# Two of a batch's transpositions taken from TensorE: 32x32 blocks on VectorE, moved into place over DRAM

**Profiler page.** How to read it: one execution, slowest core, us unless ns; L and a number is a source line. 1 busy time by engine, 2 the same in 40 slices (tenths; PEclk the granted TensorE clock), 3 DMA queues, 4 the chain that set the end, 5 groups by cost and what they waited for, 6 DMA issues and landing times.

```text
span 938.5 us, 20794 instructions
## 1 busy us (share of the span) xinstructions
PE 898.4 (96%) x6628; PEld 851.5 (91%) x6628; DVE 760.1 (81%) x3209; ACT 694.3 (74%) x1606; POOL 590.9 (63%) x709
## 2 busy tenths in 40 slices
PE   6689999999999999999999999999999999999974
PEld 4688999999999999999999999999999999999863
DVE  5568888898888888988888898888889888888762
ACT  3557778788777878877778888777778877777642
POOL 2345576666767776666676666667676676776532
PEclk9889999999999999999999999999999999999986
DMA  7101111110111111101111110011111011100000
GB/s 260 46 1 35 36 46 47 45 46 15 34 46 45 47 46 47 28 31 35 46 46 46 46 46 13 35 46 46 46 47 46 18 34 42 35 24 12 13 12 22
DMA packets 20668, 38.91 MB, mean 41 GB/s; under 512 B 2641, under 2 KB 3153, under 8 KB 20561
## 3 DMA queue, kind: packets, MB, share of 16 engines
q1 hardware_dynamic: 20560, 37.60, 12.9%
HBM read 29.21 MB, written 8.39 MB: 40 GB/s over the span
## 4 chain that ended last, share of the span: by engine, by line
PE 91%; DVE 3%; ACT 2%; POOL 1%; issue 1%; DMA 1%; SPq 1%; POOLq 0%; ACTq 0%; DVEq 0%
PE bank L382 86%; PE bank L408 3%; PE bank L401 2%; DMA b_half<-in_b 1%; DVE norm_bn L887 0%; DVE t L1149 0%; POOL al L1326 0%; POOL all L1295 0%; POOL z3l L1295 0%; ACT bank L770 0%; DVE sxl L906 0%; SPq L338 0%; ACT x L659 0%; DVE bank L1251 0%; DVE w3l L906 0%
## 5 line engine op out<-in xcount | busy, mean ns | idle before, releaser
L1306 POOL TENSOR_TENSOR norm_va<-norm_mv,eps_ln 128x2 f32<-128x2 f32 x96 | 33.1, 357 | 154.9 <-DVE norm_mv L894 154.8
L659 ACT ACTIVATE x<-t,norm_shift,norm_rstd 128x256 f32<-128x256 f32 x128 | 70.0, 594 | 28.1 <-DVE norm_shift L901 26.2
L1313 POOL TENSOR_TENSOR norm_rstd<-norm_va,root 128x2 f32<-128x2 f32 x128 | 88.2, 696 | 3.0
L906 DVE TENSOR_TENSOR zl<-bank,zh 128x256 fp32r<-128x256 f32 x64 | 27.1, 425 | 64.5 <-ACT t L659 64.3
L382 PE MATMUL bank<-w3h,x3th 128*128 128x258 f32 (+1 forms) x256 | 73.0, 367 | 1.8 <-DVE y L1258 1.8
L1295 POOL TENSOR_TENSOR all<-al,alh 128x512 fp32r<-128x512 f32 x32 | 41.5, 1298 | 45.3 <-ACT alh L659 45.3
L382 PE MATMUL bank<-w3h,x3tl 128*128 128x258 f32 (+1 forms) x256 | 67.2, 344 | 0.0
L382 PE MATMUL bank<-w3l,x3th 128*128 128x258 f32 (+1 forms) x256 | 67.0, 343 | 0.0
L659 ACT ACTIVATE x<-qv,norm_shift,norm_rstd 128x256 f32<-128x256 f32 x64 | 35.0, 594 | 41.9 <-DVE norm_shift L901 41.9
L1326 POOL TENSOR_TENSOR al<-al,at 128x512 f32<-128x512 f32 x32 | 41.7, 1304 | 36.4 <-DVE al L1224 36.4
L770 ACT ACTIVATE bank<-bank,cols 128x256 f32<-128x256 f32 x128 | 51.6, 442 | 16.9 <-PE bank L382 16.9
(11 more groups left out here) (204 smaller groups left out, 3590.4 us busy)
## 6 DMA issues: line engine op xcount, KB each, us to landing
xm<-in_xm SPq DMA_DIRECT2D x32, 257.0 KB, 2.7
xt<-in_xt SPq DMA_DIRECT2D x32, 256.0 KB, 3.7
at<-in_at SPq DMA_DIRECT2D x32, 256.0 KB, 3.0
out<-xo SPq DMA_DIRECT2D x32, 256.0 KB, 3.2
w_raw<-in_w SPq DMA_DIRECT2D x1, 768.0 KB, 7.1
x<-in_w_l SPq DMA_DIRECT2D x1, 512.0 KB, 3.5
w_raw<-in_w SPq DMA_DIRECT2D x1, 512.0 KB, 5.3
xo<-in_w SPq DMA_DIRECT2D x1, 512.0 KB, 5.2
```

The costliest lines, as they stand in the source:

```text
L659: return nc.scalar.activation(out, src, ACT.Identity, **kw)
L906: return v.tensor_tensor(out, whole, f(high), ALU.subtract)
L1306: g.tensor_tensor(norms[n].va[:, :], norms[n].var, (eps_quarter if n == 1 else eps_ln)[:, :], ALU.add).then_inc(norms[n].s_va.sem, 1)
L1313: g.tensor_tensor(norms[n].rs[:, :], norms[n].var if n == HIDDEN else norms[n].va[:, :], root[:, :], ALU.pow).then_inc(norms[n].s_rs.sem, 1)
```

**Starting point.**

- time, median of 2 runs: 939.02 us (938.65 to 939.39)
- the profiled execution's own time: 940.25 us
- its span: 938.5 us
- mean granted TensorE clock: 0.979 of full speed
- PE busy: 898.4 us, 96%
- DVE busy: 760.1 us, 81%
- ACT busy: 694.3 us, 74%
- POOL busy: 590.9 us, 63%
- DMA engines busy, mean; moved: 13%; 38.91 MB
- chain of work that ended last: PE 91% of the span, DVE 3%, ACT 2%
- of it, the transpositions of x2 and x3 (line 408): 3%

**Computes.**

```python
# x (32, 256, 256), adj (32, 256, 256), both float32; F = 256
x = layernorm(x + L0(x, adj))       # graph layer: relu([x, adj@x / deg] @ W0.T)             -> x1
x = layernorm(x + L1(x, adj))       # two hypergraph convolutions, 256 -> 512 -> 256         -> x2
x = layernorm(x + L2(x, adj, mask)) # below                                                  -> x3
x = layernorm(x + L3(x, adj))       # below                                                  -> out

def L2(X, adj, mask):
    q, k = split(X @ Wqk); v = X @ Wv                   # X = x2, columns: all of Wqk and Wv
    w = mask / sqrt(256) * sum(q * (adj @ (k * mask)), -1)
    return softmax(w)[:, :, None] * v

def L3(X, A):
    Xw = X @ Wv + bv                                    # X = x3
    e = leaky_relu(Xw @ aw[:d] (row) + Xw @ aw[d:] (column) + ab)
    T = A * exp(e); T = T / rowsum(T)
    return relu(X @ Wk[0] + (T @ X) @ Wk[1] + (T @ T @ X) @ Wk[2] + biases)
```

**Patch.** For batches 3 to 29 `l2_tr` and `l3_tr` do nothing. VectorE transposes each 32x32 block of x2 and x3 in two instructions per tensor (`blocks`: 128x256 each, strided output), SyncE writes the result to a DRAM scratch (one transfer of 256 KB) and, once that has landed, reads it back in four transfers, one for each 32 partitions, which puts the blocks in their transposed places (`move_blocks`). ScalarE takes the high part from that tile in SBUF in place of PSUM, and GpSimd, in place of VectorE, subtracts for the low part (`l2_moved_low`, `l3_moved_low`). Batches 0 to 2, 30 and 31 go over TensorE as before. The stage lists of all five engines have another order, and some stages another skew. The raw w2 weights share the space of the new x3 tiles. The diff, cut to its core:

```diff
+BLK = 32
+Q = P // BLK
+TR_FIRST, TR_LAST = 3, 2
...
+    def by_pe(self, back=0):
+
+        return not TR_FIRST <= self.c - back < B - TR_LAST
+
+    def turns(self, by_pe):
+
+        return sum(self.by_pe(n) == by_pe for n in range(self.c + 1))
...
+        x2b, x2t = sb("x2b", [P, Q, KF, KN, BLK]), sb("x2t", [P, Q, KF, KN, BLK])
...
+        x3bt = sb("x3bt", [P, 2, Q, KF, KN, BLK])
+        x3b, x3t = x3bt[:, 0, :, :, :, :], x3bt[:, 1, :, :, :, :]
...
+        def scratch(name):
+            return nc.dram_tensor(name, (2, P, Q, KF * KN * BLK), F32, kind="Internal").ap()
+
+        x2s, x3s = scratch("x2_blocks"), scratch("x3_blocks")
+
+        def moved(tile):
+
+            return tile.rearrange("p k (m a j) -> p a k m j", a=Q, j=BLK)
...
-            steps_of(sp, [(load_x, 0), (load_adj, 1), (store, 6)], {None: (load_w0,), load_adj: (load_ident, load_w1_w2, load_l2, load_l3)})
+            def move_blocks(dst, src, scratch, written, moved_in, b):
+
+                n, k = b.turns(False), b.slot(2)
+                sp.dma_start(scratch[k, :, :, :], src.rearrange("p q k m j -> p q (k m j)")).then_inc(written, 16)
+                sp.wait_ge(written, 16 * n)
+                for q in range(Q):
+                    sp.dma_start(dst[BLK * q:BLK * (q + 1), :, :, :, :].rearrange("p a k m j -> p a (k m j)"),
+                                 scratch[k, :, q, :].rearrange("(a i) x -> i a x", a=Q)).then_inc(moved_in, 16)
+
+            def l2_move(b):
+                if not b.by_pe():
+                    sp.wait_ge(s_x2b, KN * b.turns(False))
+                    reuse(sp, s_x2tl, b)
+                    move_blocks(x2t, x2b, x2s, x2s_out, x2t_in, b)
+
+            def l3_move(b):
+                if not b.by_pe():
+                    sp.wait_ge(s_x3b, KN * b.turns(False))
+                    reuse(sp, s_x3tl, b)
+                    move_blocks(x3t, x3b, x3s, x3s_out, x3t_in, b)
+
+            steps_of(sp, [(load_x, 0), (l2_move, 3), (load_adj, 0), (l3_move, 3), (store, 6)], {None: (load_w0,), load_adj: (load_ident, load_w1_w2, load_l2, load_l3)})
...
             def l2_tr(b):
                 first(b, c_m2)
-                reuse(pe, s_esum, b)
-                transposes(A2, x2[:, b.slot(2), :, :], s_x2, b).then_inc(s_x2tr, 1)
+                if b.by_pe():
+                    reuse(pe, s_esum, b)
+                    transposes(A2, x2[:, b.slot(2), :, :], s_x2, b).then_inc(s_x2tr, 1)
...
                 reuse(pe, s_x3tl, b)
+                reuse(pe, s_t2, b)
...
                 s = b.slot(RING)
                 ready(pe, s_x2mh, b)
-                ready(pe, s_x2tl, b)
+                reuse(pe, s_esum, b)
+                if b.by_pe():
+                    ready(pe, s_x2tl, b)
...
             def l3_tr(b):
-                transposes(B2, x3[:, b.slot(2), :, :], s_x3, b).then_inc(s_x3tr, 1)
+                if b.by_pe():
+                    transposes(B2, x3[:, b.slot(2), :, :], s_x3, b).then_inc(s_x3tr, 1)
...
             stages = [
-                (l2_w_rows, 3), (l1_v, 2), (l0_dn_rows, 1), (l3_y01, 4), (l0_y, 0), (l3_p2, 4), (l1_sx, 1),
-                (l1_y, 2), (l0_az, 0), (l3_tr, 3), (l3_p1, 4), (l1_r, 1), (l2_tr, 2), (l3_y2, 3), (l1_s, 0),
-                (l2_q, 2), (l2_agg, 2), (l3_si_rows, 3), (l2_v, 2),
+                (l2_q, 3), (l0_dn_rows, 1), (l3_si_rows, 4), (l2_v, 3), (l2_w_rows, 3), (l3_y01, 4), (l0_y, 0),
+                (l3_p2, 4), (l1_sx, 1), (l1_y, 2), (l0_az, 0), (l3_tr, 3), (l3_p1, 4), (l1_r, 1), (l2_tr, 2),
+                (l1_s, 0), (l2_agg, 2), (l3_y2, 3), (l1_v, 1),
...
             def l2_x2th(b):
-                ready(act, s_x2tr, b)
                 reuse(act, s_v2mm, b)
-                copy(x2th[:, :, :], tiles(A2)).then_inc(s_x2th, 1)
+                if b.by_pe():
+                    act.wait_ge(s_x2tr, b.turns(True))
+                    copy(x2th[:, :, :], tiles(A2)).then_inc(s_x2th, 1)
+                else:
+                    act.wait_ge(x2t_in, 16 * Q * b.turns(False))
+                    copy(moved(x2th), x2t[:, :, :, :, :]).then_inc(s_x2th, 1)
...
             def l3_x3th(b):
-                ready(act, s_x3tr, b)
                 if b.follows(1):
                     act.wait_ge(s_y01mm, b.count(KN, 0))
-                copy(x3th[:, :, :], tiles(B2)).then_inc(s_x3th, 1)
+                if b.by_pe():
+                    act.wait_ge(s_x3tr, b.turns(True))
+                    copy(x3th[:, :, :], tiles(B2)).then_inc(s_x3th, 1)
+                else:
+                    act.wait_ge(x3t_in, 16 * Q * b.turns(False))
+                    copy(moved(x3th), x3t[:, :, :, :, :]).then_inc(s_x3th, 1)
...
             stages = [
-                (l0_x1, 2), (l3_alh, 5), (l0_dn_rows, 2), (l0_x1h, 2), (l3_y01, 5), (l0_split_at, 1), (l1_uh, 3),
-                (l0_z, 1), (l2_x3, 4), (l3_z3h, 5), (l0_split_x, 0), (l1_sxh, 2), (l0_hbh, 1), (l3_x3th, 4),
-                (l0_hbl, 1), (l1_x2, 3), (l1_r1, 2), (l2_x2th, 3), (l1_x2mh, 3), (l3_y2h, 4), (l1_r1h, 2),
-                (l1_sq, 2), (l2_q, 3), (l1_sh, 1), (l3_exps, 4), (l2_exp, 3), (l3_out, 5),
+                (l3_z3h, 5), (l1_sxh, 2), (l0_hbh, 1), (l0_hbl, 1), (l1_x2, 3), (l1_x2mh, 3), (l1_r1, 2),
+                (l3_x3th, 4), (l1_sq, 2), (l1_r1h, 2), (l1_sh, 1), (l0_split_x, 0), (l2_x2th, 3), (l3_y2h, 4),
+                (l0_x1, 1), (l0_x1h, 1), (l2_q, 3), (l3_exps, 4), (l0_dn_rows, 1), (l3_out, 5), (l2_exp, 3),
+                (l3_alh, 4), (l3_y01, 4), (l1_uh, 2), (l0_split_at, 0), (l0_z, 0), (l2_x3, 3),
...
 
-                ready(dve, s_smm, b)
+                dve.wait_ge(s_sh, b.count(KN, KN))
...
             def l2_x2tl(b):
-                ready(dve, s_x2th, b)
-                low(x2tl[:, :, :], tiles(A2), x2th[:, :, :]).then_inc(s_x2tl, 1)
+                if b.by_pe():
+                    ready(dve, s_x2th, b)
+                    low(x2tl[:, :, :], tiles(A2), x2th[:, :, :]).then_inc(s_x2tl, 1)
+
+            def blocks(dst, src, s_src, moved_in, s_blocks, b):
+
+                if not b.by_pe():
+                    if b.turns(False) > 1:
+                        dve.wait_ge(moved_in, 16 * Q * (b.turns(False) - 1))
+                    for m in range(KN):
+                        dve.wait_ge(s_src, b.count(KN, m + 1))
+                        v.transpose(dst[:, :, :, m, :].rearrange("p q k j -> p k q j"),
+                                    src[:, m, :].rearrange("p (k q j) -> p k q j", q=Q, j=BLK)).then_inc(s_blocks, 1)
+
+            def l2_blocks(b):
+                blocks(x2b, x2[:, b.slot(2), :, :], s_x2, x2t_in, s_x2b, b)
+
+            def l3_blocks(b):
+                blocks(x3b, x3[:, b.slot(2), :, :], s_x3, x3t_in, s_x3b, b)
...
             def l3_x3tl(b):
-                ready(dve, s_x3th, b)
-                low(x3tl[:, :, :], tiles(B2), x3th[:, :, :]).then_inc(s_x3tl, 1)
+                if b.by_pe():
+                    ready(dve, s_x3th, b)
+                    low(x3tl[:, :, :], tiles(B2), x3th[:, :, :]).then_inc(s_x3tl, 1)
...
             stages = [
-                (l2_max, 3), (l3_leaky, 4), (l0_dn, 1), (l2_sum_recip, 3), (l2_softmax, 3), (l0_dn_floor, 1),
-                (shift, 0, 1), (l0_dn_recip, 1), (l0_dnv, 1), (l2_t, 3), (l1_hidden_mean, 2),
-                (l1_hidden_mean_square, 2), (row_stats, 2, 3), (l1_hidden_var, 2), (mean_var, 2, 3),
-                (l1_hidden_var_floor, 2), (l0_h, 0), (l1_u, 2), (l0_edge_floor, 0), (l0_zl, 0), (l3_row_sum, 4),
-                (l0_edge_recip, 0), (shift, 2, 3), (l3_row_recip, 4), (l0_edge_high, 0), (l3_z3, 4),
-                (l0_edge_low, 0), (l1_sx_degrees, 1), (l1_t, 2), (row_stats, 1, 2), (l0_degree, 0),
-                (mean_var, 1, 2), (l0_degree_recip, 0), (l1_sxl, 1), (l0_r, 0), (shift, 1, 2), (l3_r, 4),
-                (l0_t, 0), (l3_t, 4), (l3_x3tl, 3), (row_stats, 3, 4), (row_stats, 0, 0), (l2_x2tl, 2),
-                (mean_var, 0, 0), (mean_var, 3, 4), (l1_x2ml, 2), (l3_sji, 3), (l3_y2l, 3), (l1_r1l, 0, 1),
-                (l1_r1l, 1, 1), (l2_w, 2), (l1_sl, 0), (shift, 3, 4),
+                (l3_leaky, 4), (l2_max, 3), (l1_u, 2), (l2_sum_recip, 3), (l2_softmax, 3), (l2_t, 3),
+                (row_stats, 2, 3), (mean_var, 2, 3), (l0_h, 0), (l0_edge_floor, 0), (l0_edge_recip, 0),
+                (l0_zl, 0), (l3_row_sum, 4), (shift, 2, 3), (l3_row_recip, 4), (l0_edge_high, 0), (l3_z3, 4),
+                (l1_sx_degrees, 1), (l3_blocks, 3), (l1_t, 2), (row_stats, 1, 2), (mean_var, 1, 2),
+                (l0_edge_low, 0), (l0_degree, 0), (l1_sxl, 1), (l0_degree_recip, 0), (shift, 1, 2), (l0_r, 0),
+                (l2_blocks, 2), (l3_r, 4), (l0_t, 0), (l1_x2ml, 2), (row_stats, 0, 0), (l3_x3tl, 3),
+                (mean_var, 0, 0), (l3_t, 4), (l1_r1l, 0, 1), (l1_r1l, 1, 1), (l0_dn, 0), (l0_dn_floor, 0),
+                (shift, 0, 0), (row_stats, 3, 4), (l0_dn_recip, 0), (mean_var, 3, 4), (l1_sl, 0), (l2_x2tl, 2),
```

(31 more changed lines are left out.)

**Forecast.** TensorE was taken to bound the kernel: 939.0 us less 32.4 us of transpositions gives 906.6 us, and 3 us for turns with VectorE or GpSimd late led to a predicted 910 us, range 902 to 940 us.

**Outcome.** New time over old: 1.106, so slower.

The changed kernel takes 1039.12 us (median of 2 runs, 1038.86 to 1039.39) against 939.02 us: 1.106 of the time before, with a 95% interval of 1.104 to 1.109. It is slower by 100 us, where 910 us had been forecast.

What follows compares the result with a forecast made beforehand.

Steps and rivals of the forecast that it cites:

- TensorE bounds the kernel, and its eight transpositions cost 1.20 us a batch, 32.4 us in all: TensorE, busy all 650.00 us from 150 to 800 us, loses 1.20 us in each of 27 batches, 32.4 us.
- the prediction's own sum: Whole kernel: 939.0 less 32.4 gives 906.6 us, plus 3 us for late turns, predicted as 910 us.
- If it stays as full as it was: TensorE after the change: still as fully busy, so the time would be 906.6 us before late turns.
- with room: Engines taking added work: VectorE near 23.6 of 26.1 us a batch, 90%; GpSimd from 18.5 to 21.1 us.
- The block transpositions at 0.41 us: VectorE: four added at 0.41 us, two subtractions of 0.67 us removed, 0.3 us more; strided writes may cost more.
- GpSimd takes two subtractions of 1.30 us: GpSimd gains two subtractions of 1.30 us, going from 18.5 to 21.1 us a batch.
- A write and a read of 3.0 us each, some 8 us of way: Path from x2 or x3 to its transpose: grows by write, read, transposition and GpSimd's 1.30 us, some 8 us.
- The new lists leave time for it, but less for x3: The longer path fits the new lists, with less time for x3, needed by last-layer products late in the same turn.
- 3 us for turns in which an engine is late: Allowance of 3 us in all for turns where VectorE or GpSimd is late.
- The strongest other way, TensorE waits 2 us in each of 27 batches, 961 us: x3's path or VectorE at 90% does not fit: 906.6 + 54 = 961 us; slower by over 2% had chance 0.16.
- the goal: Turn per batch the prediction expected after the change: 26.1 us, against 27.3 us before by its count.

**Why the prediction was wrong.**

**The main cause** is the new stage lists by themselves: they cost 58.6 of the 100 us. With the transfers, the block transpositions and GpSimd's added subtractions all left out, and TensorE's transpositions of the 27 middle batches gone too, the kernel still took 997.6 us against 939.0; only the lists and a few waits that moved with them differ then. Some 22 us of these lie in the middle turns (27.95 in place of 27.13 us) and some 35 at the two ends, where TensorE still transposes.

In the middle turns the lists close a loop that is longer than TensorE's work. Without its transpositions TensorE's own work is some 26.3 us a turn (27.13 less 0.71 to 0.88, see the first point below); the turn is 27.9 us, so TensorE waits some 1.6 us in each. The profile shows only 0.6 us of them as idle, since most matmuls are drawn 0.28 us long where the next one starts 0.12 us after them.

Before, the chain of waits between 500 and 560 us holds TensorE alone, whose work fills the 27.13 us; there `l1_v`, the product that reads r1h and r1l, came in the next turn, 7.4 us after the end of `l1_r`, the product that they are made from (521.7 to 529.1 us), with other products between. In the new list only `l1_s`, `l2_agg` and `l3_y2` stand between. In the kernel with nothing added these are done before r1l is there, and `l1_v` starts 4.8 us after `l1_r` (525.1 to 529.9 us); the chain shows that ScalarE makes x2 and its masked copy ahead of the bias stage from which r1h and r1l follow. `l2_q` and `l2_v` now have 0.4 us of other products between them, where ScalarE's copy of q alone takes 0.6 us; and in the changed kernel the product of hbh and ht waits another 0.9 us for the VectorE stage that ends the first layer's sum. That the lists cost this is measured; which of these distances would have to grow is read from the chain of waits and was not tried, nor were the old lists without TensorE's transpositions. The old lists did bear the change's added work beside them, on tiles that nobody reads, at 956.9 us, with TensorE's transpositions still in.

All of this rests on each engine taking its stages in the order of its list. The Trainium skill, "PSUM — Partial Sum Buffer", section "Engine vs sequencer instructions", says that the queues of ScalarE, VectorE and GpSimd are strict first in, first out. The runs agree: swapping two VectorE stages cut one of TensorE's waits from 0.94 to 0.16 us and raised another to 0.45 us, and the time stayed (1003.5 against 1004.8 us).

**The second cause**, 34 us, was the write of x2's blocks to DRAM. It was issued behind a store and two loads of 256 KB each and took 4.3 us; issuing those three earlier made it 2.0 us, the middle turn 28.06 in place of 29.51 us and the kernel 1004.8 us. About 9 us of the 34, an estimate, belong to the clock, which stood at 0.94 to 0.95 in the six longest turns (TensorE busy 28.6 in place of 27.1 us) and at 1.00 from 300 to 800 us afterwards.

**The loss at the ends** is part of the 58.6 us of the lists. It comes of the five batches that TensorE still transposes in lists with no time for it: moving four of the five over DRAM as well took the kernel with the store and loads issued early from 1004.8 to 984.6 us. Of the 7 us that are left of the 100 (1004.8 less 997.6), 3 us lie in the middle turns (28.06 against 27.95 us); the rest is not clear of the spread of single times, some 4 us.

Point by point:

- *TensorE bounds the kernel, and its eight transpositions cost 1.20 us a batch, 32.4 us in all.* The bound is right for the kernel before, the price is too high. The 26.3 us it was taken from are the time in which some transposition was in work, and each is drawn over the start of what follows. In the kernel before (start, us, what):

```profile
516.98 0.60 PE L408 MATMUL bank<-ident,x 128*128 128x128 f32 x4
517.34 0.48 PE L382 MATMUL bank<-z3h,alh 128*128 128x256 f32 x2
...
521.69 0.60 PE L408 MATMUL bank<-ident,x 128*128 128x128 f32 x4
522.04 0.49 PE L382 MATMUL bank<-w3h,x3th 128*128 128x258 f32 x2
```

From start to start the eight take 0.71 us, and by their ends, as the chain of waits counts them (0.44 us for four), 0.88 us: 19 to 24 us in 27 batches, and 918 to 923 us by the prediction's own sum (939.0 less these, and 3). Even these were never collected, since another loop, not TensorE's work, bounds the kernel after.

- *"If it stays as full as it was."* This is the step that failed. TensorE fell from 650.0 to 606.6 us busy in 650. Engines "with room" were counted by their busy time, and nothing was said of how far apart the new lists put a product and the stage that needs it. The lists were in the diff, and the loop could have been followed in them: `l1_v` had moved from the start of a turn to its end.
- *The block transpositions at 0.41 us.* Near: 0.445 and 0.419 us. Leaving them out changed the kernel without transfers from 1002.6 to 1002.2 us and its turn by 0.1 us, so they cost next to nothing there.
- *GpSimd takes two subtractions of 1.30 us.* The size was right (1.28 and 1.30 us). Cutting them to two columns took the kernel without transfers and block transpositions from 1002.2 to 997.6 us, but 4.2 of these 4.6 us lie ahead of batch 0, where nothing was cut; the middle turn stayed at 27.95 us.
- *A write and a read of 3.0 us each, some 8 us of way.* Near for x3, whose write took 2.0 us. For x2 the way was 9.9 us from the end of the block transposition to the low part, because of the 4.3 us write; with a write of 2.0 us it was 8.1 us. The transposition itself, which the 8 us included, adds 0.9 us. That three other transfers are issued just ahead of it stands in SyncE's list in the diff and was not read.
- *"The new lists leave time for it, but less for x3."* Wrong way round: it was x2 that came late.
- *3 us for turns in which an engine is late.* Off by a factor of forty: 132 us came on top of the 906.6 us, of which 9 to 13 are the transpositions' price and the rest waits, a lower clock and the turns at the ends.
- *The strongest other way, TensorE waits 2 us in each of 27 batches, 961 us.* Right in kind, and near in size for the middle turns without the slow write (28.0 less 26.3 us), but it was charged to x3's path or to VectorE's load, and the ends were not in it.

**What to carry to other kernels.**

When a change comes with new orders of the engines' work, price the orders first: take from the trace how long after each product the stage that needs it starts, and see which of those distances the new list shortens; an engine's idle share says nothing about that. When TensorE is full, taking work from it pays only until the next loop through the other engines' lists, and here that loop (27.9 us) stood above both the goal and the old turn (27.13 us) before any work was moved. Price what is taken away by start to start: the busy time of a group also counts its overlap with the instructions around it. Before a transfer that something waits for, look at what the same queue issues in the microseconds ahead of it.

**What the runs showed that had not been expected.**

- A write of 256 KB to DRAM issued right behind three transfers of the same size took 4.3 us, and with none issued just ahead 2.0 us, as long as a read of 64 KB in 512-byte rows.
- Moving 28.4 MB more over DRAM (67.27 against 38.91 MB) left the middle turn as it was (28.06 against 28.05 us) when the transfers were spaced, with the DMA engines' share at 0.24 in place of 0.13.
- Four float32 transpositions of 128x128 in a row cost TensorE 0.36 us from the first to the next product's start (0.44 us by their ends), though each is shown 0.27 us long.
- 2.6 us of work on GpSimd, busy 63% of the time, cost 1.1 us a turn at one place of its list and nothing of that at another (28.8 against 27.7 us).
- Which wait closes the loop was not unique: with the loads early, with a VectorE stage moved and with the block transpositions gone, the chain went through three different stages, and the turn was 28.0, 28.0 and 27.9 us. That one list, rather than all together, sets that length was not tried.
